# Four-head score runs, and the transposed input and second projection in PSUM bank ps_h

### Which function is being tuned?

```python
xn = layernorm(x)
q, k, v = split(xn @ Wq.T + bq), split(xn @ Wk.T + bk), split(xn @ Wv.T + bv)   # 16 heads of 8
q, k = rope(rmsnorm(q, norm_w)), rope(rmsnorm(k, norm_w))
pattern = square(einsum('bqhd,bkhd->bhqk', q, k) / 8) * causal
attn = xn + einsum('bhqk,bkhd->bqhd', pattern, v).reshape(B, S, 128) @ Wo.T
g = softmax(layer_norm(xn, rn_g, rn_b) @ router_w.T)            # 4 experts, the best 2 are used
hid = relu(layer_norm(einsum('bsd,edh->bseh', xn, w1), ln_g, ln_b))   # hidden size 256
out = sum over the top 2 of weight * (hid[e] @ w2[e])
result = x + attn + layer_norm(out, on_g, on_b)
```

### Which lines change?

Transposed input and second projection are written to ps_h, so the list of ps_a becomes shorter and that of ps_h longer: transpose_x waits for the last ReLU of the batch before, the first projection for the copies of the norms, and hidden(0) for both copies of the projections. A group's four heads are scored in one run that waits for both squared halves of the group before. The lists of PE and ACT have a new order, and on DVE xt_low and router_logits(2) come ahead of x_twice_low. In the setup, the Gram matrix of the weights goes to a bank of ps_s.

```diff
--- before.py
+++ after.py
@@ -205,6 +205,7 @@
         ps_h = ps("ps_h", [128, 512])
         ps_o = ps("ps_o", [128, 512])
         ps_a = ps("ps_a", [128, 512])
+        ps_p = [ps_a, ps_h]
 
 
         loaded_w1 = signal("loaded_w1", 16 * 3)
@@ -289,7 +290,7 @@
         s_rank = signal("s_rank", 4)
         s_weight = signal("s_weight", 4)
         s_scale_e = signal("s_scale_e", NT)
-        s_scores = signal("s_scores", 2 * NG)
+        s_scores = signal("s_scores", NG)
         s_probs = signal("s_probs", 2 * NG)
         s_masked = signal("s_masked", 2 * NG)
         s_pv = signal("s_pv", NG)
@@ -477,7 +478,7 @@
                     v.tensor_copy(eps_s[:, t], ps_z[:, 16:16 + 2 * HEADS]).then_inc(v_chain.sem, 1)
                 chain[0] += NT
                 dve.wait_ge(gram_high.sem, 1)
-                v.scalar_tensor_tensor(gram_l[:], ps_h[:], 1.0 / HID, gram_h[:].bitcast(F32),
+                v.scalar_tensor_tensor(gram_l[:], ps_s[:, 2, :], 1.0 / HID, gram_h[:].bitcast(F32),
                                        ALU.mult, ALU.subtract).then_inc(gram_done.sem, 1)
                 dve.wait_ge(router_b_ps.sem, 1)
                 link(v.tensor_copy(router_b[:], ps_o[:, 0:EXPERTS]))
@@ -541,13 +542,13 @@
                 dve.wait_ge(s_xt_h.sem, s_xt_h.at(n, 1))
                 if s_hid.due(n - 2, NG):
                     dve.wait_ge(s_hid.sem, s_hid.at(n - 2, NG))
-                v.tensor_tensor(xt_l[p][0:D - 1, :], ps_a[0:D - 1, 0:SEQ], xt_h[p][0:D - 1, :].bitcast(F32),
+                v.tensor_tensor(xt_l[p][0:D - 1, :], ps_h[0:D - 1, 0:SEQ], xt_h[p][0:D - 1, :].bitcast(F32),
                                 ALU.subtract).then_inc(s_xt_l.sem, 1)
 
             def rope_cos(n, t):
                 dve.wait_ge(s_proj.sem, s_proj.at(n, t + 1))
                 v.tensor_tensor(rope1[:, t * 2 * D:(t + 1) * 2 * D].rearrange("p (h d) -> p h d", d=DH),
-                                ps_a[:, 0:2 * D].rearrange("p (h d) -> p h d", d=DH),
+                                ps_p[t][:, 0:2 * D].rearrange("p (h d) -> p h d", d=DH),
                                 cos_t[:, t:t + 1, :].to_broadcast([128, 2 * HEADS, DH]),
                                 ALU.mult).then_inc(s_rope1.sem, 1)
 
@@ -775,10 +776,11 @@
                 if has_h:
                     scale_z(h, q)
                 if has_n:
+                    xt_low(n, q)
+                if has_j:
+                    router_logits(j, 2)
+                if has_n:
                     x_twice_low(n, q)
-                    xt_low(n, q)
-                if has_j:
-                    router_logits(j, 2)
                 if has_m:
                     input_stats(m, p)
                 if has_j:
@@ -855,7 +857,7 @@
                 act.wait_ge(s_xt.sem, s_xt.at(n, 1))
                 if s_hid.due(n - 2, NG):
                     act.wait_ge(s_hid.sem, s_hid.at(n - 2, NG))
-                a.activation(xt_h[p][0:D - 1, :], ps_a[0:D - 1, 0:SEQ], ACT.Copy).then_inc(s_xt_h.sem, 1)
+                a.activation(xt_h[p][0:D - 1, :], ps_h[0:D - 1, 0:SEQ], ACT.Copy).then_inc(s_xt_h.sem, 1)
 
             def take_projections(n, t):
 
@@ -867,7 +869,7 @@
                         act.wait_ge(s_v.sem, s_v.at(n - 1, 1))
                     if s_lg.due(n - 1, NT):
                         act.wait_ge(s_lg.sem, s_lg.at(n - 1, NT))
-                a.activation(qkv[:, t, :], ps_a[:, 0:PROJ], ACT.Copy).then_inc(s_qkv.sem, 1)
+                a.activation(qkv[:, t, :], ps_p[t][:, 0:PROJ], ACT.Copy).then_inc(s_qkv.sem, 1)
 
             def squares(n):
                 act.wait_ge(s_qkv.sem, s_qkv.at(n, NT))
@@ -909,8 +911,8 @@
             def take_stacks(n, p, k):
 
                 act.wait_ge(s_stack_ps.sem, s_stack_ps.at(n, k + 1))
-                if k == 0 and s_scores.due(n - 2, 2 * NG):
-                    act.wait_ge(s_scores.sem, s_scores.at(n - 2, 2 * NG))
+                if k == 0 and s_scores.due(n - 2, NG):
+                    act.wait_ge(s_scores.sem, s_scores.at(n - 2, NG))
                 a.activation(qk_t[p][:, k * NG:(k + 1) * NG, :].rearrange("p g s -> p (g s)"),
                              ps_a[:].bitcast(F16), ACT.Copy).then_inc(s_qk_t.sem, 1)
 
@@ -929,7 +931,7 @@
 
             def square_scores(j, g, half):
 
-                act.wait_ge(s_scores.sem, s_scores.at(j, 2 * g + half + 1))
+                act.wait_ge(s_scores.sem, s_scores.at(j, g + 1))
                 if half == 0 and s_pv.due(j, g - 1):
                     act.wait_ge(s_pv.sem, s_pv.at(j, g - 1))
                 heads = slice(2 * half, 2 * half + 2)
@@ -949,35 +951,38 @@
                     take_stacks(j, p, 1)
                     take_std(j, p)
                 if has_n:
+                    xt_high(n, q)
+                if has_j:
+                    square_scores(j, 0, 0)
+                if has_n:
                     x_high(n, q)
-                    xt_high(n, q)
-                if has_j:
-                    square_scores(j, 0, 0)
+                if has_j:
+                    square_scores(j, 0, 1)
                     gates(j)
-                    square_scores(j, 0, 1)
+                if has_n:
+                    take_projections(n, 0)
+                    take_projections(n, 1)
+                if has_j:
+                    square_scores(j, 1, 0)
+                    square_scores(j, 1, 1)
+                if has_n:
+                    squares(n)
+                if has_j:
                     relu(j, 0)
-                if has_n:
-                    take_projections(n, 0)
-                if has_j:
-                    square_scores(j, 1, 0)
-                if has_n:
-                    take_projections(n, 1)
-                    squares(n)
-                if has_j:
-                    square_scores(j, 1, 1)
-                    relu(j, 1)
                     square_scores(j, 2, 0)
                     square_scores(j, 2, 1)
+                    relu(j, 1)
                 if has_n:
                     high_half(n)
+                if has_j:
+                    square_scores(j, 3, 0)
+                    square_scores(j, 3, 1)
+                if has_n:
                     widen(n)
                 if has_j:
                     relu(j, 2)
-                    square_scores(j, 3, 0)
                 roots2(m, 0)
                 roots2(m, 1)
-                if has_j:
-                    square_scores(j, 3, 1)
                 if has_n:
                     take_stacks(n, q, 0)
                 if has_j:
@@ -1000,7 +1005,7 @@
                 act.wait_ge(loaded_on_b.sem, loaded_on_b.per)
                 a.activation(on_b_rows[:], on_b_raw[:], ACT.Copy).then_inc(on_b_high.sem, 1)
                 act.wait_ge(gram_ps.sem, 1)
-                a.activation(gram_h[:], ps_h[:], ACT.Copy, scale=1.0 / HID).then_inc(gram_high.sem, 1)
+                a.activation(gram_h[:], ps_s[:, 2, :], ACT.Copy, scale=1.0 / HID).then_inc(gram_high.sem, 1)
 
             batches(act, batch, {-2: setup_first, -1: setup_stage_a}, 1)
 
@@ -1144,7 +1149,7 @@
                 for e in range(EXPERTS):
                     for c in range(CH):
                         w_t = w1_ct[:, e * CH + c, :]
-                        last = t_.matmul(ps_h[:, e * D:(e + 1) * D], w_t, w_t, start=(c == 0), stop=(c == CH - 1))
+                        last = t_.matmul(ps_s[:, 2, e * D:(e + 1) * D], w_t, w_t, start=(c == 0), stop=(c == CH - 1))
                 last.then_inc(gram_ps.sem, 1)
 
                 pe.wait_ge(router_taken.sem, 1)
@@ -1173,10 +1178,12 @@
 
             def transpose_x(n, p):
                 pe.wait_ge(s_xn.sem, s_xn.at(n, NT))
-                if s_std_t.due(n - 1, 1):
-                    pe.wait_ge(s_std_t.sem, s_std_t.at(n - 1, 2))
-                for t in range(NT):
-                    last = t_.transpose(ps_a[:, t * 128:(t + 1) * 128], xn[p][:, t, :], ident)
+                if s_relu.due(n - 1, 0):
+                    pe.wait_ge(s_relu.sem, s_relu.at(n - 1, 0))
+                elif s_qkv.due(n - 1, NT):
+                    pe.wait_ge(s_qkv.sem, s_qkv.at(n - 1, NT))
+                for t in range(NT):
+                    last = t_.transpose(ps_h[:, t * 128:(t + 1) * 128], xn[p][:, t, :], ident)
                 last.then_inc(s_xt.sem, 1)
 
             def project(n, p, t):
@@ -1184,15 +1191,15 @@
                     if known(n) and n == 0:
                         pe.wait_ge(xt_set.sem, 1)
                     pe.wait_ge(s_xt_l.sem, s_xt_l.at(n, 1))
-                else:
-                    pe.wait_ge(s_qkv.sem, s_qkv.at(n, t))
-                three_passes(ps_a[:, 0:PROJ], x_halves(p, t), (proj_h[:], proj_l[:])).then_inc(s_proj.sem, 1)
+                    if s_std_t.due(n - 1, 1):
+                        pe.wait_ge(s_std_t.sem, s_std_t.at(n - 1, 2))
+                three_passes(ps_p[t][:, 0:PROJ], x_halves(p, t), (proj_h[:], proj_l[:])).then_inc(s_proj.sem, 1)
 
             def gram(n, p, t):
                 if t == 0:
```

(72 more changed lines are left out.)

### What does the profiler show before the change?

How to read it: one execution, slowest core, us unless ns; L and a number is a source line. 1 busy time by engine, 2 the same in 40 slices (tenths; PEclk the granted TensorE clock), 3 DMA queues, 4 the chain that set the end, 5 groups by cost and what they waited for, 6 DMA issues and landing times.

```text
span 661.9 us, 20552 instructions
## 1 busy us (share of the span) xinstructions
PE 577.6 (87%) x6342; PEld 457.0 (69%) x6342; DVE 534.7 (81%) x2464; ACT 456.0 (69%) x878; POOL 287.5 (43%) x431
## 2 busy tenths in 40 slices
PE   1549988999999999999999999999999999999995
PEld 0426776777777777777677777777777777777774
DVE  5856888888888889888888888888888988888874
ACT  1236777777777777777776777777777777777772
POOL 3614343445434434454354344544443445444432
PEclk9857999999999999999999999999999999999999
DMA  6000000000000000000000000000000000000000
GB/s 170 7 8 10 10 18 10 18 17 11 16 16 16 12 11 16 16 10 14 16 16 13 11 16 16 14 9 16 16 16 8 16 16 16 8 16 8 9 9 17
DMA packets 21301, 11.36 MB, mean 17 GB/s; under 512 B 1926, under 2 KB 21136, under 8 KB 21276
## 3 DMA queue, kind: packets, MB, share of 16 engines
q1 hardware_dynamic: 21276, 11.04, 6.0%
HBM read 6.85 MB, written 4.19 MB: 17 GB/s over the span
## 4 chain that ended last, share of the span: by engine, by line
PE 80%; issue 6%; ACT 6%; DVE 5%; SPq 1%; ACTq 1%; DMA 1%; POOLq 0%; DVEq 0%
PE ps_o L1283 19%; PE ps_z L1255 14%; PE ps_h L1166 5%; PE ps_h L1270 5%; PE ps_h L1168 4%; PE ps_h L1167 4%; PE ps_a L1213 4%; PE ps_s L1236 4%; PE ps_a L1199 3%; PE ps_a L1166 3%; ACT qkv L870 2%; PE ps_a L1200 2%; PE ps_o L1292 2%; PE ps_a L1179 2%; PE ps_a L1168 2%
## 5 line engine op out<-in xcount | busy, mean ns | idle before, releaser
L1018 POOL TENSOR_SCALAR_AFFINE_SELECT probs<-probs 128x512 f32<-128x512 f32 x256 | 164.4, 642 | 317.9 <-ACT probs L936 316.3
L936 ACT ACTIVATE probs<-ps_s 128x768 f32<-128x768 f32 x256 | 202.6, 808 | 17.1 <-PE ps_z L1255 16.8
L1283 PE MATMUL ps_o<-w_sb,hid_t 128*128 128x128 f32 x1024 | 142.5, 282 | 3.0 <-DVE acc L727 2.8
L1283 PEld LDWEIGHTS ps_o<-w_sb,hid_t 128*128 128x128 f32 x1024 | 124.2, 191 | 15.9 <-issue 11.9
L943 ACT ACTIVATE hid_t<-ps_h 128x512 f32<-128x512 f32 x128 | 76.8, 600 | 64.9 <-PE ps_h L1270 46.6
L1255 PE MATMUL ps_z<-probs,vz 128*32 128x256 f32 (+1 forms) x2048 | 103.8, 332 | 0.0
L1255 PEld LDWEIGHTS ps_z<-probs,vz 128*32 128x32 f32 x2048 | 55.5, 109 | 38.8 <-issue 8.8
L1166 PE MATMUL ps_h<-xt_h,w_h 128*128 128x256 f32 x256 | 75.2, 294 | 0.0
L1168 PE MATMUL ps_h<-xt_h,w_l 128*128 128x256 f32 x256 | 72.4, 283 | 0.0
L1270 PE MATMUL ps_h<-std_t,b_rows 128*128 128x256 f32 x256 | 72.3, 282 | 0.0
L1167 PE MATMUL ps_h<-xt_l,w_h 128*128 128x256 f32 x256 | 72.0, 281 | 0.0
(11 more groups left out here) (161 smaller groups left out, 1212.5 us busy)
## 6 DMA issues: line engine op xcount, KB each, us to landing
x_in<-in_L_attn_x SPq DMA_DIRECT2D x32, 128.0 KB, 2.1
out<-y SPq DMA_DIRECT2D x32, 128.0 KB, 1.8
w_raw<-in_L_ffn_w SPq DMA_DIRECT2D x1, 512.0 KB, 4.1
w_last<-in_L_ffn_w SPq DMA_DIRECT2D x1, 512.0 KB, 8.3
ln_g_all<-in_L_ffn_ln_g SPq DMA_DIRECT2D x1, 512.0 KB, 9.9
w_sb<-in_L_ffn_w SPq DMA_DIRECT2D x1, 512.0 KB, 4.0
consts<-in_constants SPq DMA_DIRECT2D x1, 162.0 KB, 2.9
w_raw<-in_L_attn_Wq SPq DMA_DIRECT2D x1, 64.0 KB
```

The costliest lines, as they stand in the source:

```text
L936: a.activation(probs[g % 2][:, heads, :], ps_s[:, heads, 0:3 * 128], ACT.Square, scale=1.0 / DH).then_inc(s_probs.sem, 1)
L1018: g_.affine_select(out=diagonal, in_=diagonal, compare_op=ALU.is_ge, fill=0.0, base=0, pattern=[[0, 2], [0, 2], [1, 128]], channel_multipl ...
L1283: last = t_.matmul(ps_o[:, t * D:(t + 1) * D], hid_t[e % 2][:, at:at + 128], w2_sb[:, e * CH + c, :], start=(c == 0), stop=(c == CH - 1))
```

### What were the times without the change?

| | |
|---|---|
| time, median of 3 runs | 661.79 us (661.71 to 661.82) |
| profiled execution | 663.7 us, span 661.9 us |
| PE busy | 577.6 us, 87% of the span |
| DVE busy | 534.7 us, 81% |
| ACT busy | 456.0 us, 69% |
| POOL busy | 287.5 us, 43% |
| mean granted TensorE clock | 0.975 of full speed |
| chain that ended last | PE 80%, issue 6%, ACT 6%, DVE 5% |

### What was expected?

TensorE, busy 87% of the span, was taken as the bound. By batch, minus 1.4, minus 0.3, plus 2.3, 0.9 and 0.7 gave 2.2 us more; over 31 batches 68 us, hence 730 us, range 685 to 765.

### Did it help?

Run time went up by 10.4%.

The changed kernel takes 731.35 us (730.44 to 733.08), against 661.81 us before: a ratio of 1.104 (95% interval 1.102 to 1.106), slower by 69.5 us. The profiled execution took 730.4 us, its span is 728.7 us.

A forecast was written before the change was run, and what follows sets the result against it.

The forecast's parts named there:

- Main cause: At hidden(0) on TensorE: sharing ps_h with the second projection, it waits until that is copied out, a 2.3 us stall.
- The step that failed: On VectorE: gate_total waits for gates, which ScalarE runs behind a second squaring (0.81 us) and x_high (0.41 us).
- First hidden layer: hidden(0) on TensorE: second copy done 4.5 us after attention_out, with about 2.2 us of work between; 2.3 us a batch.
- Second hidden layer behind its ReLU: hidden(1) on TensorE: relu(0) stands behind two squarings and the squares, so hidden(1) waits 0.9 us a batch.
- Masks and stacks: Later masks and stacks, pushed back by the late copy, add perhaps 0.7 us a batch.
- removed waits: TensorE's waits for the first projection copy (0.8 us) and attention norms (0.6 us) go: minus 1.4 us a batch.
- merged score runs: On TensorE: merging the score runs spares perhaps 0.3 us a batch.

### Why was the prediction right?

The time (730 us predicted, 731.35 measured) and the way to it hold; one step named the wrong instruction, and the terms were mis-sized against each other.

- **Main cause, right.** The change gave bank ps_h two more tenants, so that the first expert's hidden layer has to wait until the second projection has been copied out, and the same change laid ScalarE's list out so that this copy comes late. PE then stands idle 1.76 us in the batch shown, 52.6 us in all. With the copy made early and the new banks, four-head score runs and PE order all kept, that wait fell to 6.9 us and the time from 731.4 to 675.5 us: 56 of the 69.5 us lost. The wait itself is 45.7 us of the 56. PE's busy time also fell, by 11.3 us; part of that is the clock, which no longer fell after the wait (see the last section), and the rest was not taken apart.
- **The step that failed.** The prediction let the late copy follow from the gate's exponential, which stands behind the rounding of x and a second squaring. With the exponential put back ahead of that squaring, alone, the kernel took 733.3 us: nothing was won. By the trace the last link was the other instruction that the list had moved, the rounding of x: VectorE's next step (x_twice_low, here 0.71 us) waited for it, and the input statistics behind that ended at 303.83, after the exponential's end at 303.49. The two ends lie only 0.34 us apart, so the exponential is the next in line: that it won nothing alone does not say that the rounding of x alone would win everything. The run with the early copy moved three things together (the rounding of x, the exponential, and the read of the second projection ahead of VectorE's output statistics). Its trace divides them: VectorE's weighted sum of the expert outputs (combine) begins 0.45 us after the attention's last matmul instead of 1.45, by the first two, and the read comes another 0.85 us sooner by the third. The rounding of x was not moved alone.
- **Terms of the sum, by batch.** First hidden layer: 2.3 us predicted, 1.76 measured; the second copy ended 4.1 us after the attention's last matmul, not 4.5, and PE's work in between filled 2.4 us, not 2.2. Second hidden layer behind its ReLU: 0.9 predicted, 0.44 measured. Masks and stacks: 0.7 predicted, 0.38 for the masks and 1.05 for the stacks measured. Their sum is 3.6 instead of 3.9 us. Less the 1.4 us of removed waits, which were sized rightly, that is the 2.2 us by which the batch grew (19.0 to 21.2), as predicted. The prediction also took off 0.3 us for the merged score runs, which no run shows apart: before, PE had idled only 0.1 us in all ahead of its scores, and its busy time in the batch shown fell from 17.5 to 17.3 us. That the total came within 2 us is luck: two terms too large by 1.0 us together met one too small by 0.7 and this 0.3.
- **Masks and stacks, the wrong reason.** They were said to be pushed back by the late copy. With the copy early they still cost 12.7 and 35.0 us. The masks' wait belongs to the new order: the last mask of the second group of heads stands behind the sine part of the rotation on GpSimd while PE now asks for it sooner. Moving either PE's use of the masks back or the masks forward took this wait away and 14.5 us with it (661.0 us each). The wait for the stacks of q and k stayed at 35 to 41 us in both; how much of it is PE's order and how much slower VectorE work is open.
- **The transposed input's bank, a gain.** The transposed input in ps_h with all old lists took 644.3 us, 18 us faster than before: it removes the wait of 18.1 us for the norms' copy and adds none. The change contained this gain and lost it in the rest. The second projection in ps_h was not run with the old lists; with its copy early, 6.9 us of its wait were left. That the four-head score runs cost nothing is argued from the trace alone (in the changed kernel PE idles 0.1 us before them in all); they were not run apart.

### What carries over to other kernels?

When a PSUM tile moves to another bank, list what else uses that bank and follow the reader that frees it back through its in-order list: here the freeing copy hung on a VectorE step 2.1 us behind the matmul that it read. A bank move and a new instruction order are two changes: the move of the transposed input alone won 18 us, and the whole lost 70. When a late engine is found, read in its own list what it had last waited for: of two small instructions that had both been moved, the suspected one, put back alone, won nothing, because the other ended later.

### What did the runs show of the hardware?

VectorE instructions took longer beside GpSimd ones. The stack copies in the kernel before, with no GpSimd instruction at that time:

```profile
310.74 0.29 DVE L586 COPY stack<-stack 128x512 f16<-128x512 f16 x1
...
310.95 0.35 DVE L592 COPY stack<-stack 128x256 f16<-128x256 f16 x2
```

The same work in the changed kernel:

```profile
314.30 0.68 DVE L581 TENSOR_TENSOR stack<-rope_qk,stack 128x512 f16<-128x512 f32 x1
...
314.47 1.01 POOL L1023 TENSOR_SCALAR_AFFINE_SELECT probs<-probs 128x512 f32<-128x512 f32 x1 [2.04 <-ACT probs L938]
...
315.01 0.61 DVE L587 COPY stack<-stack 128x512 f16<-128x512 f16 x1
...
315.45 0.80 POOL L1043 TENSOR_TENSOR vz<-qkv,r 128x128 f32<-128x128 f32 x2
315.55 0.78 DVE L593 COPY stack<-stack 128x256 f16<-128x256 f16 x2
```

The copies take 1.39 instead of 0.64 us, and GpSimd's mask, which began during the first of these VectorE instructions, 1.01 instead of 0.64 us. The rotation's sum, 0.68 us on average before, took 1.09 us beside masks. x_twice_low took 0.71 us beside a mask in the changed kernel, and 0.42 us where the early copy put it ahead of that mask. VectorE's busy time grew from 534.7 to 558.5 us for the same instructions. No run moved only the overlap, so this is seen in the traces and not shown by an experiment. The Trainium skill, page "SBUF — State Buffer", section "Who interferes with whom", says that VectorE copies in a two-port mode, and VectorE instructions with two SBUF inputs beside GpSimd instructions that read SBUF, share a port pair with GpSimd as a lock, so that whichever comes second is blocked, and that a reduction on this chip is not touched. The traces agree: the reduction of the squares took 0.68 us in the first batch of the kernel before, with GpSimd idle, and 0.68 us beside the sine part of the rotation in the changed kernel.

TensorE's granted clock fell in some batches of the changed kernel. hidden(0), the first expert's hidden layer, in two batches: its first matmul, behind PE's wait, and a later one, which took 0.41 us in one batch and 0.28 us in the other. The windows below give, third from the end, the granted clock of the same stretches, 0.50 and 1.00:

```profile
285.13 0.38 PE L1171 MATMUL ps_h<-xt_h,w_h 128*128 128x256 f32 x1 [1.76 <-issue]
...
286.16 0.41 PE L1172 MATMUL ps_h<-xt_l,w_h 128*128 128x256 f32 x1
...
306.83 0.36 PE L1171 MATMUL ps_h<-xt_h,w_h 128*128 128x256 f32 x1 [1.76 <-issue]
...
307.50 0.28 PE L1172 MATMUL ps_h<-xt_l,w_h 128*128 128x256 f32 x1
```

```profile
285.40:288.60 3.20, 3.20 (x19) 2.25 (x19) 0.71 (x7) 2.40 (x5) 2.74 (x4) 0.50 0.03 8
306.60:309.80 3.20, 2.53 (x23) 1.97 (x24) 1.61 (x12) 3.20 (x7) 2.23 (x3) 1.00 0.00 0
```

In seven of the 30 batches in which PE waits before hidden(0), the clock fell from 1.00 to 0.50 of full speed (from 2.4 to 1.2 GHz) 0.1 to 0.6 us after that wait ended, and stayed there for about 3.4 us; each of these batches took about 0.5 us longer than its neighbours, some 3.5 us in all. The other waits are as long and show no fall, so what decides between them is open. In the kernel before, and in the run with the early copy, where the wait is 0.25 us, the clock stayed at 1.00 after the first 60 us. The prediction's sum had no term for this.
